# Half of the node stage's ReLU scaling on ScalarE, and the statistics of a product taken a turn later

**Profile.** One profiled execution on the slowest core, in us unless ns is written; L12 is line 12 of the kernel. 1 busy time (PEld: TensorE's weight loads), 2 busy tenths in 40 slices (PEclk: granted clock), 3 DMA queues, 4 the chain that ended last, 5 costly groups with the idle time before them and its releaser, 6 DMA issues. The chain is left out here.

```text
span 5962.5 us, 83046 instructions
## 1 busy us (share of the span) xinstructions
PE 3576.0 (60%) x20253; PEld 2893.9 (49%) x20253; DVE 4538.0 (76%) x9881; ACT 2129.5 (36%) x5553; POOL 3189.2 (53%) x3170
## 2 busy tenths in 40 slices
PE   6505554543222199996454888885999964444442
PEld 3202222322222199996111777674899963444442
DVE  9868886886788677787775788885676758888886
ACT  0003333443222144442565344443333324444443
POOL 7514446775777555551001444442565537777776
PEclk9856665555555589897565799897777876666655
DMA  2116653333666554441343556653999954443442
GB/s 55 41 38 188 188 175 90 100 103 89 86 98 98 80 96 93 88 93 39 113 139 116 96 111 110 111 111 66 187 208 205 207 154 112 111 108 108 108 108 66
DMA packets 519843, 669.14 MB, mean 112 GB/s; under 512 B 236610, under 2 KB 255521, under 8 KB 519758
## 3 DMA queue, kind: packets, MB, share of 16 engines
q1 hardware_dynamic: 414070, 567.45, 29.0%
q0 software_dynamic: 100992, 99.78, 20.7%
q10 hardware_dynamic: 4696, 1.07, 0.1%
HBM read 375.19 MB, written 296.99 MB: 113 GB/s over the span
## 5 line engine op out<-in xcount | busy, mean ns | idle before, releaser
L810 POOL DMA_INDIRECT ra_g<-x,last_i x392 | 376.2, 960 | 418.8 <-DVEq L2421 308.5
L810 POOL DMA_INDIRECT rb_g<-sum2a,last_i x392 | 399.7, 1020 | 280.4 <-DVEq L2421 153.0
L810 POOL DMA_INDIRECT a_g<-h,last_i x392 | 386.4, 986 | 287.2 <-DVEq L1816 176.7
L1857 PE MATMUL rb_m_ps<-wrel,rb_by_rel 128*128 128x64 f32 x3136 | 456.4, 320 | 42.6 <-DVEq L2441 42.6
L1857 PEld LDWEIGHTS rb_m_ps<-wrel,rb_by_rel 128*128 128x128 f32 x3136 | 452.1, 235 | 47.3 <-DVEq L2441 47.3
L821 POOL DMA_INDIRECT out<-a_y,out_i x392 | 402.2, 1026 | 135.9 <-issue 118.5
L810 POOL DMA_INDIRECT ca_g<-x_info,src_i x392 | 388.5, 991 | 159.7 <-issue 119.3
L810 POOL DMA_INDIRECT cb_g<-sum0a,last_i x392 | 401.4, 1024 | 131.8 <-issue 128.8
L810 POOL DMA_INDIRECT a_g<-sum2b,last_i x392 | 395.5, 1009 | 119.5 <-issue 119.5
L1857 PE MATMUL a_m_ps<-wrel,a_by_rel 128*128 128x64 f32 x3136 | 398.9, 293 | 0.0
L1857 PEld LDWEIGHTS a_m_ps<-wrel,a_by_rel 128*128 128x128 f32 x3136 | 393.4, 209 | 0.0
(11 more groups left out here) (625 smaller groups left out, 10511.2 us busy)
## 6 DMA issues: line engine op xcount, KB each, us to landing
x_info<-nf_x SPq DMA_DIRECT2D x48, 528.0 KB, 2.7
z_nodes<-nf_z SPq DMA_DIRECT2D x49, 512.0 KB, 3.1
rb_nz<-z_nodes SPq DMA_DIRECT2D x49, 512.0 KB, 10.4
nf_x<-in_x SPq DMA_DIRECT2D x48, 512.0 KB, 4.6
rb_nx<-in_x SPq DMA_DIRECT2D x48, 512.0 KB, 6.7
out<-rb_ny SPq DMA_DIRECT2D x48, 512.0 KB, 5.3
state<-a_s SPq DMA_DIRECT2D x49, 264.0 KB, 3.7
sum0a<-ca_s SPq DMA_DIRECT2D x49, 256.0 KB, 2.5
```

What stands on the lines that cost most here:

```text
L810: return pool.indirect_dma_start(out=tile, out_offset=None, in_=dram_t, in_offset=bass.IndirectOffsetOnAxis(ap=idx, axis=0))
L1857: last = nc.tensor.matmul(m_ps[:, t * D:(t + 1) * D], by_rel[:, rr, t * P:(t + 1) * P], wrel[:, which, rr, :], start=(rr == 0), stop=(rr = ...
```

**Old kernel.**

| | before |
|---|---|
| time, median of 3 runs (lowest to highest) | 5964.02 us (5959.38 to 5967.57) |
| profiled execution: its own time, its span | 5964.16 us, 5962.5 us |
| mean granted TensorE clock, share of full speed | 0.693 |
| busy in the span: TensorE matmul, VectorE, ScalarE, GpSimd | 60%, 76%, 36%, 53% |
| first and last start of the copy to `z` (49 of them) | 444.1 us, 915.6 us |
| stretch from 620 to 770 us, busy: TensorE, VectorE, ScalarE, GpSimd | 77.59, 121.71, 50.47, 68.32 us of 150 |

**Task.**

```python
h = jnp.maximum(_layernorm(x, axis=-1), 0.0)
x = x + _L0_gnn_ref(h, edge_index, ...)
h = jnp.maximum(_layernorm(x, axis=-1), 0.0)
x = x + _L1_gnn_ref(h, edge_index, edge_type_8, ...)
h = jnp.maximum(_layernorm(x, axis=-1), 0.0)
x = x + _L2_gnn_ref(h, edge_index, edge_type_8, ...)   # begins with ... + h @ root1, then a batch norm over all nodes
h = jnp.maximum(_layernorm(x, axis=-1), 0.0)
x = x + _L3_gnn_ref(h, ...)
```

**Modification.** ScalarE gets a new step `bend` right behind `norm`: it makes the second half of `h` (8 of 16 columns of nodes) with one ReLU instruction per column, once VectorE has the scales; VectorE makes only the first half, in one instruction. TensorE waits for both. The `bn_stats` of a product move from behind `back` into `middle`, between `front(c+1)` and `back(c+1)`, and there take the product of chunk c-2; those of the last two chunks stand behind the loop.

```diff
+                    def bend(c):
+
+                        ready(act, scaled, c)
+                        free(act, h_turned, c)
+                        for t in range(T, TN):
+                            last = nc.scalar.activation(h[c.k][:, t, :], x2[c.k][:, t, :], ACT.Relu,
+                                                        scale=scale[c.k][:, t:t + 1])
+                        last.then_inc(h_bent[c.k], 1)
...
-                    leading(act, CH, norm, product)
+
+                    def norm_and_bend(c):
+                        norm(c)
+                        bend(c)
+                    leading(act, CH, norm_and_bend, product)
...
                         ready(pe, h_ready, c)
+                        ready(pe, h_bent, c)
...
+                        free(dve, h_bent, c)
                         st.mark(dve.tensor_scalar(scale[c.k][:, :], info[c.k][:, :, 1], 0.0, None, ALU.is_equal))
...
                     def middle(c):
-                        pass
+                        if not (isinstance(c.half, int) and c.half == 0):
+                            seen(at(c.half - 1, c.k))
...
                         st.link(dve.tensor_tensor(scale[c.k][:, :], scale[c.k][:, :], mean[c.k][:, :], ALU.mult))
+                        dve.sem_inc(scaled[c.k], 1)
 
                         free(dve, h_turned, c)
-                        dve.scalar_tensor_tensor(h[c.k][:, :, :], x2[c.k][:, :, :], 0.0, bc(scale[c.k][:, :], TN),
+                        dve.scalar_tensor_tensor(h[c.k][:, 0:T, :], x2[c.k][:, 0:T, :], 0.0, bc(scale[c.k][:, 0:T], T),
                                                  ALU.max, ALU.mult).then_inc(h_ready[c.k], 1)
 
-                    def finish(c):
+                    def seen(c):
...
-                    skewed(dve, st, CH, front, middle, back, finish)
+                    skewed(dve, st, CH, front, middle, back, lambda c: None)
+                    seen(at(CH // 2 - 1, 1))
+                    seen(at(CH // 2, 0))
```

More of the change, by code:

```diff
@@ L1081, in nodes_first @@
                 (gathered, got_out, x_in, x_out, merged, centred, squared, summed, rooted, h_ready,
-                 h_turned, ht_ready, z_made, z_ready, z_seen, z_out) = [sems("nf_" + n, ctx) for n in (
+                 h_turned, ht_ready, z_made, z_ready, z_seen, z_out, scaled, h_bent) = [sems("nf_" + n, ctx) for n in (
                      "gathered", "got_out", "x_in", "x_out", "merged", "centred", "squared", "summed",
-                     "rooted", "h_ready", "h_turned", "ht_ready", "z_made", "z_ready", "z_seen", "z_out")]
+                     "rooted", "h_ready", "h_turned", "ht_ready", "z_made", "z_ready", "z_seen", "z_out",
+                     "scaled", "h_bent")]
                 block = ctx.enter_context(nc.Block())
```

**Forecast.** The prediction took ScalarE's in-order loop and the product it waits for to bound the node stage: a turn of about 11.0 us, 48 turns each 1.1 to 1.2 us longer adding 54 us, giving 6018 us, range 5990 to 6045.

**Effect.** New time over old: 1.0114, so slower.

The changed kernel takes 6027.37 us (median of 4 runs, 6024.01 to 6039.1) against 5961.7 us for the kernel before in the same comparison: 65.7 us more. The ratio of the two on record is 1.0114, with a 95% interval of 1.0095 to 1.0133. The time lies in the range of the prediction.

What follows compares the result with a forecast made beforehand.

Steps and rivals of the forecast that it cites:

- The engine that sets the pace: Node stage: VectorE sets the 9.90 us turn, ScalarE waits only 1.32 to 1.40 us for it and would take over.
- The main cause: ScalarE's in-order loop: 0.63 us wait for scales plus 2.0 us of bend lengthen the chain by 2.6 us; turn about 11.0.
- VectorE's gain: Node stage: statistics fill a 1.12 us wait, scaling halves from 1.23 us; some 1.7 us a turn, but turning into waiting.
- The way to end faster: Product's matmuls at 711 ns, not 1061, by higher clock: turn 9.6 us, time about 5950 us; chance of faster 0.06.
- The wait for both halves: TensorE's transposes in the node stage: waiting for the new half costs nothing, since TensorE is then waiting for the copy.

**Why the prediction was right, and what it left out.**

**The engine that sets the pace.** A turn is the time from one chunk's squares to the next one's. The prediction said that VectorE sets the turn of the node stage, but that ScalarE's loop is only 1.3 to 1.4 us shorter, so that ScalarE would take over. It did. Before, each squares instruction waited for VectorE's subtraction; after the change it starts right behind ScalarE's copy to `z`, and VectorE's wait for the squares has grown from 1.12 to 2.61 us.

**The main cause.** ScalarE runs its instructions in the order of the program. With the bend (ScalarE's eight ReLU instructions) put ahead of its copy of the transposes, that copy, the product that TensorE makes from it, the copy of the product and the next squares are all late by the bend and by the wait for VectorE's scales ahead of it. The prediction put that at 2.6 us (0.63 us of wait and 2.0 us of work). The copy moved from 0.21 to 2.82 us behind the square root: 2.61 us. Some 1.5 us of it was room: the squares' wait for VectorE, 1.39 us in the mean, and 0.10 us that the prediction did not count, since squares that follow the copy to `z` without a wait start 0.92 us behind its start although it lasts 1.02 us. The turn grew from 9.83 to 10.91 us, where 11.0 was forecast, and 48 turns by 51.7 us, where 54 was. Three runs show that this is the cause. With the bend alone and the statistics in their old place, the stage takes as long as with the whole change (523.2 against 523.5 us). With four columns bent instead of eight, a turn is 0.91 us shorter. With all eight bent between ScalarE's two copies, where it waits some 4 us for the product anyway, a turn is 8.41 us and the kernel takes 5893.25 us against 5965.86 us before.

The eight instructions took 2.02 us, 332 ns each by the median, so (2.02 - 0.33)/7 = 0.24 us from one start to the next, where the prediction took 0.25 from a like group in a later stage:

```profile
L1145 ACT ACTIVATE nf_h<-nf_x,nf_scale x392: 331/332/349, 431.8 to 957.1; 128x64 f32<-128x64 f32 x196
```

The Trainium skill, "ScalarE: Activation LUTs", section "What ACT_TABLE_LOAD costs", states 186 ns plus 0.833 ns an element for an ACTIVATE with immediate scale and bias, about 93 ns more for each of these that is a pointer operand (here the scale), and an overlap of about 93 ns back to back. An estimate from that page is 186 + 53 + 93 = 332 ns for 64 elements, and 239 ns from start to start; the trace agrees with both.

**VectorE's gain.** The prediction put it at 1.7 us a turn, 80 us in all, if VectorE stayed the limit, and said that it would turn into waiting. It did turn into waiting with the change as made. Taken by itself it is real: with the statistics moved alone the kernel took 5921.07 us, 44.8 us less than before, since they run while VectorE would wait for the squares. But the size was too large. The statistics alone gave 0.98 us a turn (9.83 to 8.85), where the prediction counted 1.12. With the bend moved out of the way, between ScalarE's copies, the two halves together gave 1.42 us a turn, not 1.7; there the squares waited for VectorE in 11 of 44 turns, 5.2 us in all, and VectorE for the squares once, 0.2 us, so that neither engine held the other up for long.

**The way to end faster.** The prediction's way to a gain was that the product's matmuls all run at their shortest, 711 ns. They did not: their median is 1061 ns before and after.

**The wait for both halves.** The prediction held that TensorE's wait for the new half of `h` costs nothing. The traces bear this out: in the trace after, its transposes waited for ScalarE's half once, at the first chunk, for 29.1 us; before they waited so once for VectorE's `h`, for 27.7 us.

**What it left out.** The sum was made from the node stage alone. The measured 65.7 us is 14 us more than the 51.7 us of that stage; without them the time would be about 6013 us, which is inside the range too, so the hit does not hang on them. In the profiled executions most of what is over lies in layer1_scores, a stage with the same code in all kernels, which took from 800.9 to 855.4 us in seven profiles, while TensorE's mean granted clock there went from 0.86 to 0.78. With the changed kernel run once more the difference was 57.6 us. The kernel with only ScalarE's half of the change has a node stage as long (523.2 us) and came out 44.1 us over. So the part beyond the stage is most likely the spread of another stage; whether a few microseconds of it come from the change was not settled.

**What to carry to other kernels.**

When work is moved to an engine with idle time, ask which of its waits the work will stand in: here ScalarE's wait for the product took the work up when it stood between the copy that feeds TensorE and the copy that waits for it, and not when it stood ahead of both. ScalarE was idle for over half of each turn (busy for 50.47 of 150 us before). Against the kernel with only the statistics moved, whose node stage took 425.0 us, the same eight instructions made it 98.5 us longer ahead of the two copies and 21.3 us shorter between them. And where a change has two halves, try them alone: here a gain of 45 us was hidden by a loss.

**What the runs showed of the hardware.**

The stage `layer1_scores`, with the same instructions each time, took 800.9, 814.5, 815.3, 824.7, 826.8, 836.3 and 855.4 us in seven profiles. TensorE is busy there for over 80% of the time, and its mean granted clock went from 0.86 in the shortest to 0.78 in the longest (0.80 and 0.82 with the changed kernel run twice), while the busy time of VectorE stayed at 620 to 621 us. The clock has two levels, 1.2 and 2.4 GHz, and the mean tells how the stretch is shared between them; what sets that share from one execution to the next was not found. The Trainium skill, "TensorE: Matmul & The Clock Gate", Part 1, states that the number of matmuls run at the low level differs from run to run of the same kernel. The two profiles of the changed kernel agree with that, with 836.3 us at 0.80 and 824.7 us at 0.82. A difference of some 15 us between two medians of a few runs of this kernel is therefore read from the stage that was changed first, and from the total second.
